# Linear attention and a mixture of experts on eight cores: the first products set ahead of the second fold, and the router's two passes and the splits behind it set in another order

## The chip, the cores and the metric

The kernel runs on the eight cores of one Trainium2 chip. Each core has five engines with queues of their own: TensorE (PE, with its weight loads as PEld), VectorE (DVE), ScalarE (ACT), GpSimd (POOL) and SyncE (SP, which here issues all loads and stores). The metric is device microseconds of the slowest core, lower is better. Times are given in us.

## The reference

One transformer block over x of shape (4, 1024, 128). Cut to what matters:

```python
xn = _layernorm(x)
# causal linear attention, 16 heads of 64
q, k, v = heads(xn @ wq.T), heads(xn @ wk.T), heads(xn @ wv.T)
phi = lambda t: exp(t @ omega.T - 0.5 * sum(t * t)) / 8      # per head
kv, ks = cumsum(phi(k) outer v), cumsum(phi(k))              # over the tokens
att = (phi(q) . kv) / (phi(q) . ks + 1e-6)
# mixture of 8 experts, hidden 192, two chosen per token
w, idx = top_k(xn @ Wr, 2);  comb = softmax(w) at idx
ffn = sum_e comb[:, e] * ((silu(xn @ W1[e]) * (xn @ W3[e])) @ W2[e])
return x + att @ wo.T + bo + ffn
```

## The kernel before

Two cores share one of the four batch rows. Each core gets eight tiles of 128 tokens: four of the prefix and four of its own. The attention part runs in twelve steps: steps 0 to 3 make the keys of the prefix tiles, then steps 4, 6, 8, 10 make keys and steps 5, 7, 9, 11 queries of the core's own tiles. Each step has two halves of 512 columns; one half is a **unit**, so there are 24 units, 0 to 23.

A unit on TensorE is `raw(u)` (keys or queries) and `project(u)` (the argument of the features), three products each, since each float32 matrix is split into a high and a low part (L992 to L994: high x high, high x low, low x high). The projection uses weights that are **folded** on the chip first: `fold(f)` multiplies wk or wq with omega (L1012); folds 0 and 1 are the halves for keys, 2 and 3 those for queries. ScalarE takes the high part of each fold from PSUM (`take_fold`), VectorE the rest (`fold_lower`). In the same way wk, wq and wv, the normalised and turned tokens x, and the FFN weights are split. Behind a unit, ScalarE squares the raw values, VectorE sums the squares by head (`norms`, L783) and forms the argument (`exponents`, L793), and ScalarE takes the exponential (`features`). Keys and queries of own tiles are turned on TensorE (`turn`, L1099) and copied to k_t by VectorE (`take_turn`, L803) or to q_t by ScalarE.

Each engine works off its own queue in the order of the code, and waits on semaphores. The products that go through PSUM before a next engine takes them share a ring of five banks; the list `order` says which product gets which bank, and TensorE waits (`take_bank`) until the product that held a bank before has been taken. The semaphores that matter here: `wk_low_ready`, `fold_low`, `x_low_ready` ahead of a unit, `folded` from TensorE to ScalarE, `gate_gap`, `gate_exp` and `gate_done` in the router.

The start: TensorE runs seven products on ones (`keep_busy(WARM_UP)`, L1124), then fold 0, turns the first two tiles, then fold 1, then unit 0. ScalarE splits both halves of wk, then takes x and the folds. GpSimd makes the low halves of wk.

The router: `gate_logits` on TensorE in step 4, the first top-1 pass on VectorE at the end of step 4 (`gate_first`), the second one step later (`gate_second`, L829 to L832), the exponential on ScalarE in step 7, the weights on VectorE in step 8 (`gate_weights`), the turn on TensorE in step 9, then a store and the broadcast loads of `expert_w` on SP. GpSimd, after sums of features and clears of `state`, splits w1, w3, wo and w2 (`split`, L456 and L458, 128x1536 or 128x896 each) and has nothing then until the first hidden block (`hid_w`, L536).

After the twelve steps eight pairs of heads and twelve blocks of the FFN are worked off together, and the result is turned and stored.

Of the kernel before, what the change touches and what calls it, by code (L numbers as in the profile page):

```python
# [7 lines left out]
def linear_attention_plus_moe(nc, x, has_prefix, omega_t, wq, wk, wq_t, wk_t, wv_t, wo_t, bo, wr, w1, w3, w2, gate_rows, out):  # L8
# [7 lines left out]
    F32, F32R = mybir.dt.float32, mybir.dt.float32r  # L16
# [11 lines left out]
    HALF = 512  # L28
    HALVES = INNER // HALF
# [15 lines left out]
    with ctx:  # L45
# [191 lines left out]

        STEPS = TILES + OWN
        UNITS = HALVES * STEPS
        FOLD_Q_STEP, GATE_STEP, GATE_TURN_STEP = 1, 4, 9  # L240

        SUM_AFTER = 3

# [42 lines left out]
            return sum(turn_engine(i) == turn_engine(j) for i in range(j + 1))  # L286

        order = [("fold", 0), ("x", 0), ("fold", 1)]
        for step in range(STEPS):  # L290
            for half in range(HALVES):
                unit = HALVES * step + half
                order += [("raw", unit), ("arg", unit)]
                order += [("v", i) for i in value_units(step)[0][half:half + 1]]
                if unit in X_BEHIND:
                    order.append(("x", X_BEHIND[unit]))
                if step == FOLD_Q_STEP:
                    order.append(("fold", HALVES + half))
            order += [("v", i) for i in value_units(step)[1]]
            if step == GATE_STEP:  # L300
                order.append(("gate", 0))
            if step == GATE_TURN_STEP:
                order.append(("gate_turn", 0))
            if step - 1 >= FIRST_OWN:
                order += [("turn", turn_index(step - 1, half)) for half in range(HALVES)]
# [34 lines left out]
        LAST_DOWN = (BLOCKS - 2, BLOCKS - 1)  # L340
        X_PART = 2
        X_PARTS = TILES // X_PART
        WARM_UP = 7

        state_after = {FIRST_OWN - 1 + t: t for t in range(OWN)}
# [93 lines left out]
        def _(pool):  # L440
# [62 lines left out]
                        pool.wait_ge(phi_summed, u - HALVES + 1)  # L503
                    nc.gpsimd.tensor_tensor(phi_sum[:, at], phi_sum[:, at], phi[:, step % 2, at], ALU.add).then_inc(phi_summed, 1)  # L504

            for half in range(HALVES):
                low_half(half, wk_raw, wk_low, wk_high, wk_high_ready, wk_low_ready)
            refine_roots(1)
            sum_features(0)
            sum_features(1)  # L510
# [6 lines left out]
            for t in range(OWN):  # L517
# [3 lines left out]
            constant(nc.gpsimd.affine_select(out=causal[:, :], in_=causal[:, :], compare_op=ALU.is_ge, fill=0.0, base=0,  # L521
                                             pattern=[[1, P]], channel_multiplier=-1))
            assert done[0] == N_CONST
            split(ffn_in[0], w1_raw, w1_low, w1_high, ffn_low_ready, 1)
            split(ffn_in[1], w3_raw, w3_low, w3_high, ffn_low_ready, 1)
            split(wo_in, wo_raw, wo_low, wo_high, wo_low_ready, 1)
# [12 lines left out]
        def _(act):  # L539
# [79 lines left out]
            def roots(g):  # L619
                ts = LN_LOTS[g]  # L620
                act.wait_ge(var_ready, g + 1)
                nc.scalar.activation(std[:, ts], var_e[:, ts], ACT.Sqrt).then_inc(std_ready, 1)
# [2 lines left out]
            act.wait_ge(consts, IDENT_CONSTS)  # L625
            nc.scalar.activation(warm[:, :], ident[:, 0:1], ACT.Sqrt)
            roots(0)
            high_half(0, wk_in, wk_raw, wk_high, wk_high_ready)
            high_half(1, wk_in, wk_raw, wk_high, wk_high_ready)
            take_x(0)  # L630
            take_fold(0)
            take_fold(1)
            for step in range(STEPS):
                u = HALVES * step
                beside, behind = value_units(step)
                square(u)
                if step == 1:
                    features(0)
                if step >= 1:
                    features(u - 1)  # L640
                for i in beside[:1]:
                    values(i)
                if step == FOLD_Q_STEP:
                    take_fold(2)
                if u in X_BEHIND:
                    take_x(X_BEHIND[u])
                if step == 2:
                    high_half(0, wq_in, wq_raw, wq_high, wq_high_ready)
                if step == 3:
                    high_half(0, wv_in, wv_full, wv_high, wv_high_ready)  # L650
                if step == PREFIX_STATE_STEP:
                    take_state(FIRST_OWN - 1, state_bank[:-1])
                square(u + 1)
                if step == 0:

                    roots(1)
                if step == 2:
                    high_half(1, wq_in, wq_raw, wq_high, wq_high_ready)
                if step == 3:
                    high_half(1, wv_in, wv_full, wv_high, wv_high_ready)  # L660
                if u + 1 in X_BEHIND:
                    take_x(X_BEHIND[u + 1])
                if step >= 1:
                    features(u)
                for i in beside[1:] + behind:
                    values(i)
                if step == FOLD_Q_STEP:
                    take_fold(3)
                if step == FIRST_OWN:
                    for i in range(HALVES):  # L670
                        take_x_phi(i)
                if step == PREFIX_STATE_STEP:
                    take_state(FIRST_OWN - 1, state_bank[-1:])
                if step > FIRST_OWN:
                    take_sums_and_turns(step - 1)
                if step == GATE_TURN_STEP - 2:

                    act.wait_ge(gate_gap, 1)
                    nc.scalar.activation(p2[:, :], gap[:, :], ACT.Exp).then_inc(gate_exp, 1)
                if step == GATE_TURN_STEP:  # L680
                    act.wait_ge(gate_turned, 1)
                    nc.scalar.activation(gate_t[:, :], psum[0:OWN * EXPERTS, bank_of(("gate_turn", 0)), 0:P],
                                         ACT.Copy).then_inc(gate_copied, 1)
# [44 lines left out]
        def _(dve):  # L728
# [39 lines left out]
            def x_lower(g):  # L768
# [2 lines left out]
                nc.vector.tensor_tensor(x_low[:, cols], psum[:, bank_of(("x", g)), 0:X_PART * P], x_high[:, cols].bitcast(F32),  # L771
                                        ALU.subtract).then_inc(x_low_ready, 1)

            def fold_lower(f):
                low_part, high_part = ((fk_low, fk_high), (fq_low, fq_high))[f // HALVES]
                at = slice(f % HALVES * HALF, (f % HALVES + 1) * HALF)
                dve.wait_ge(fold_high, f + 1)
                nc.vector.tensor_tensor(low_part[:, at], psum[:, bank_of(("fold", f)), :], high_part[:, at].bitcast(F32),
                                        ALU.subtract).then_inc(fold_low, 1)
# [67 lines left out]
            refine_roots(0)  # L847
            normal(0)
            x_lower(0)
            fold_lower(0)  # L850
            moments(1)
            fold_lower(1)
            then(moments(2))
            for step in range(STEPS):
                for half in range(HALVES):
                    u = HALVES * step + half
                    norms(u)

                    if u == 0:
                        variances(1)  # L860
                    if u == 2:
                        dve.wait_ge(roots_refined, 1)
# [14 lines left out]
                if step == GATE_STEP:  # L877
                    take_logits()
                    gate_first()
                if step == GATE_STEP + 1:  # L880
                    gate_second()
                if step == GATE_TURN_STEP - 1:
                    gate_weights()
                if step - 1 >= FIRST_OWN:
                    for half in range(HALVES):
# [96 lines left out]
        def _(pe):  # L982
# [145 lines left out]
            fold(0)  # L1128
            pe.wait_ge(consts, IDENT_CONSTS)
            turn_x(0)  # L1130
            fold(1)
            for step in range(STEPS):
                beside, behind = value_units(step)
                for half in range(HALVES):
                    u = HALVES * step + half
                    raw(u)
                    project(u)
                    for summed in sums_behind(u):
                        add_to_x_phi(summed)
                    for i in beside[half:half + 1]:  # L1140
# [211 lines left out]
```

## Time and profile before

| what | us |
|---|---|
| runs shown | 159.25, 159.48, 159.59 (median 159.48) |
| span of the profiled execution, its slowest core | 157.4 |
| spans of the eight cores | 155.5 to 157.4 |
| TensorE busy | 143.2 (91%) |
| VectorE busy | 101.5 (64%) |
| ScalarE busy | 74.4 (47%) |
| GpSimd busy | 58.6 (37%) |

The span runs from a core's first instruction to its last. The profiled execution's own time is not on its page; the median of the runs lies 2.1 above the span. A busy share is a mean over stages with different limits: the page's slices show TensorE busy nearly throughout except in the first ten us, in a gap past 50 us and at the end. The granted clock of TensorE has two levels, 1.2 and 2.4 GHz, and is shown as a share of the higher one.

### The profile page before, as it was taken

To read this page: it belongs to the slowest core of one execution; us is meant where nothing else is said; L and a number is where in the kernel's file an instruction comes from. 1 tells how busy PE (TensorE), PEld (TensorE's weight loads), DVE (VectorE), ACT (ScalarE), POOL (GpSimd) and SP (SyncE) were. 2 spreads that over 40 slices of the span, in tenths; PEclk is the share of its full clock that TensorE was granted. 3 is DMA by queue.
4 is the path that set the end of the run, shared out by engine and by line. 5 is a ranking of instruction groups with operands and counts; after the bars stand their busy time and mean duration, and the time that the engine had idled before them with its cause. 6 is when DMAs were issued, how large, how long until landed. Compare 5 with 4: busy or idle time off the path is not lost.

```text
span 157.4 us, 2447 instructions; the slowest of 8 cores (155.5 to 157.4 us)
## 1 busy us (share of the span) xinstructions
PE 143.2 (91%) x884; PEld 119.8 (76%) x884; DVE 101.5 (64%) x187; ACT 74.4 (47%) x145; POOL 58.6 (37%) x60
## 2 busy tenths in 40 slices
PE   7439999999998089999999999999999999999992
PEld 7338866676996068988988788978879797888882
DVE  1436899963659981678768766657466465656554
ACT  3234887864677025878888521324223242423110
POOL 6060287999999980000000041302233330233000
PEclk9956999999999956999999999999999999999999
DMA  3899991000000000000002365574000000000001
GB/s 99 172 271 291 330 313 75 2 4 2 2 0 4 0 0 0 0 0 0 4 15 37 78 153 134 112 188 96 0 0 4 0 4 0 0 0 4 0 0 67
DMA packets 9772, 9.68 MB, mean 62 GB/s; under 512 B 1024, under 2 KB 7968, under 8 KB 9760
## 3 DMA queue, kind: packets, MB, share of 16 engines
q1 hardware_dynamic: 9760, 9.53, 22.5%
q8 instruction: 7, 0.11, 0.3%
q14 instruction: 5, 0.04, 0.1%
HBM read 9.25 MB, written 0.28 MB: 61 GB/s over the span
## 4 chain that ended last, share of the span: by engine, by line
PE 61%; DVE 2%; issue 0%; DVEq 0%
PE psum L992 12%; PE psum L994 11%; PE psum L993 11%; PE psum L1202 9%; PE psum L1184 5%; PE psum L1195 5%; PE psum L1099 4%; PE psum L1086 2%; PE psum L1218 2%; DVE q_t L803 1%; DVE x_out L978 1%; DVE x_y L973 0%; DVE y_t L967 0%; PE psum L1281 0%; PE psum L1118 0%
## 5 line engine op out<-in xcount | busy, mean ns | idle before, releaser
L536 POOL TENSOR_TENSOR hid_w<-hid,expert_w 128x512 f32<-128x512 f32 x12 | 15.6, 1299 | 69.9 <-DVE hid L929 66.0
L783 DVE TENSOR_REDUCE half_norm<-sq 128x8 f32<-128x512 f32 x24 | 16.3, 681 | 11.3 <-ACT sq L566 11.3
L566 ACT ACTIVATE sq<-psum 128x512 f32<-128x512 f32 x24 | 14.3, 598 | 12.6 <-PE psum L994 12.2
L706 ACT ACTIVATE hid_high<-hid_w 128x512 fp32r<-128x512 f32 x12 | 7.6, 632 | 24.7 <-POOL hid_w L536 24.7
L793 DVE SCALAR_TENSOR_TENSOR arg<-half_norm,psum 128x512 f32<-128x512 f32 x24 | 16.5, 687 | 2.3 <-ACT phi L576 0.4
L576 ACT ACTIVATE phi<-arg 128x512 f32<-128x512 f32 x24 | 14.9, 626 | 2.2 <-DVE arg L793 2.1
L1202 PE MATMUL psum<-v_own,masked 128*128 128x65 f32 x128 | 15.2, 272 | 0.0
L1202 PEld LDWEIGHTS psum<-v_own,masked 128*128 128x128 f32 x128 | 14.9, 192 | 0.0
L699 ACT ACTIVATE silu<-psum 128x512 f32<-128x512 f32 x12 | 7.2, 597 | 15.0 <-PE psum L994 15.0
L929 DVE TENSOR_TENSOR hid<-psum,silu 128x512 f32<-128x512 f32 x12 | 8.3, 691 | 8.4 <-ACT silu L699 8.4
L895 DVE TENSOR_TENSOR masked<-psum,causal 128x1024 f32<-128x1024 f32 x8 | 9.8, 1224 | 5.8 <-PE psum L1184 5.7
L992 PE MATMUL psum<-wk_high,x_high 128*128 128x512 f32 x16 | 8.2, 512 | 5.3 <-DVE k_t L803 5.3
L504 POOL TENSOR_TENSOR phi_sum<-phi_sum,phi 128x512 f32<-128x512 f32 x8 | 10.2, 1289 | 3.6 <-ACT phi L576 3.6
L458 POOL TENSOR_TENSOR w_low<-w_raw,w_high 128x1536 fp32r<-128x1536 f32 x3 | 10.4, 3477 | 0.2
L992 PE MATMUL psum<-x_high,w_high 128*128 128x512 f32 x24 | 10.2, 423 | 0.0
L1184 PEld LDWEIGHTS psum<-q_t,k_t 64*128 64x128 f32 x128 | 7.9, 187 | 3.0 <-issue 2.3
L1184 PE MATMUL psum<-q_t,k_t 64*128 64x128 f32 x128 | 9.6, 286 | 0.2 <-DVE q_t L803 0.2
L994 PE MATMUL psum<-x_low,w_high 128*128 128x512 f32 x24 | 9.5, 394 | 0.0
L993 PE MATMUL psum<-x_high,w_low 128*128 128x512 f32 x24 | 9.4, 391 | 0.0
L1099 PE MATMUL psum<-ident,phi 128*128 128x128 f32 x64 | 9.2, 291 | 0.0
L992 PEld LDWEIGHTS psum<-wk_high,x_high 128*128 128x128 f32 x16 | 3.3, 203 | 7.5 <-DVE k_t L803 5.7
L1099 PEld LDWEIGHTS psum<-ident,phi 128*128 128x128 f32 x64 | 8.2, 151 | 0.8 <-issue 0.2
(150 smaller groups left out, 337.4 us busy)
## 6 DMA issues: line engine op xcount, KB each, us to landing
w_raw<-w SPq DMA_DIRECT2D x3, 768.0 KB, 11.1
expert_w<-gate_rows SPq DMA_DIRECT2D x8, 256.0 KB, 9.8
expert_w<-gate_rows SPq DMA_DIRECT2D x8, 128.0 KB, 10.5
wk_rows<-wk SPq DMA_DIRECT2D x2, 256.0 KB, 5.3
wk_raw<-wk_t SPq DMA_DIRECT2D x2, 256.0 KB, 5.6
wq_rows<-wq SPq DMA_DIRECT2D x1, 512.0 KB, 5.9
wq_raw<-wq_t SPq DMA_DIRECT2D x2, 256.0 KB, 7.1
wv_full<-wv_t SPq DMA_DIRECT2D x2, 256.0 KB, 8.6
```

Of the source, the lines that this page charges most:

```text
L458: nc.gpsimd.tensor_tensor(low_part[:, at], raw_part[:, at], high_part[:, at].bitcast(F32), ALU.subtract).then_inc(ready, 1)
L536: nc.gpsimd.tensor_tensor(hid_w[:, n % 2, :], hid[:, n % 2, :], expert_w[:, n, :], ALU.mult).then_inc(weighted, 1)
L566: nc.scalar.activation(sq[:, u % 2, :], psum[:, bank_of(("raw", u)), :], ACT.Square).then_inc(squared, 1)
L576: nc.scalar.activation(phi[:, step % 2, half * HALF:(half + 1) * HALF], arg[:, u % 2, :], ACT.Exp).then_inc(phi_ready, 1)
L783: nc.vector.tensor_reduce(half_norm[:, u % 2, :], sq[:, u % 2, :].rearrange("p (h d) -> p h d", d=HEAD), AX.X, ALU.add).then_inc(norm_read ...
L793: nc.vector.scalar_tensor_tensor(arg[:, u % 2, :].rearrange("p (h d) -> p h d", d=HEAD), half_norm[:, u % 2, :].unsqueeze(2).broadcast_to( ...
L992: mm(dst, w_high, r_high, start=begin, stop=False, skip_group_check=not (begin and end))
L993: mm(dst, w_low, r_high, start=False, stop=False, skip_group_check=not (begin and end))
L994: return mm(dst, w_high, r_low, start=False, stop=end, skip_group_check=not (begin and end))
L1099: last = nc.tensor.transpose(bank[:, i * P:(i + 1) * P], phi[:, step % 2, pair * P:(pair + 1) * P], ident[:, :])
L1184: last = mm(psum[:, SCORES.start + h, at], k_t[of_head, pair, at], q_t[of_head, pair, at], start=True, stop=True)
L1202: last = mm(part[:, h * VAL:(h + 1) * VAL], masked[:, pair % 2, h, t, :], v, start=False, stop=True, skip_group_check=True)
```

## The change

Four things change their place, and two counts.

- **The start on TensorE.** Fold 1 moves behind the first unit (`FOLD_K_UNIT = 0`), and with it its place in the ring of banks. Behind the first turn of tokens stand six products on ones (`keep_busy(FILL)`); the warm-up has eight instead of seven.
- **The start on ScalarE, VectorE, GpSimd.** ScalarE takes x first, then splits half 0 of wk, takes fold 0, splits half 1, and takes fold 1 behind the first square. The low halves of wk are made by VectorE (`wk_lower`), no longer by GpSimd. On VectorE the low part of fold 1 and the moments of the last four tiles stand behind the first `norms`.
- **The router.** `gate_second` follows `gate_first` directly in step 4, the exponential and the weights come in step 5, the turn in step 7.
- **GpSimd.** Ahead of its four splits it waits for `gate_done`.

```diff
-        FOLD_Q_STEP, GATE_STEP, GATE_TURN_STEP = 1, 4, 9
+        FOLD_Q_STEP, GATE_STEP, GATE_TURN_STEP = 1, 4, 7
+        FOLD_K_UNIT = 0
...
-        order = [("fold", 0), ("x", 0), ("fold", 1)]
+        order = [("fold", 0), ("x", 0)]
...
                 order += [("raw", unit), ("arg", unit)]
+                if unit == FOLD_K_UNIT:
+                    order.append(("fold", 1))
...
-        WARM_UP = 7
+        WARM_UP, FILL = 8, 6
...
-            for half in range(HALVES):
-                low_half(half, wk_raw, wk_low, wk_high, wk_high_ready, wk_low_ready)
             refine_roots(1)
...
             assert done[0] == N_CONST
+            pool.wait_ge(gate_done, 1)
             split(ffn_in[0], w1_raw, w1_low, w1_high, ffn_low_ready, 1)
...
             roots(0)
+            take_x(0)
             high_half(0, wk_in, wk_raw, wk_high, wk_high_ready)
+            take_fold(0)
             high_half(1, wk_in, wk_raw, wk_high, wk_high_ready)
-            take_x(0)
-            take_fold(0)
-            take_fold(1)
             for step in range(STEPS):
...
                 square(u)
+                if step == 0:
+                    take_fold(1)
...
-                if step == GATE_TURN_STEP - 2:
+                if step == GATE_STEP + 1:
...
+            def wk_lower(half):
+                at = slice(half * HALF, (half + 1) * HALF)
+                dve.wait_ge(wk_high_ready, half + 1)
+                nc.vector.tensor_tensor(wk_low[:, at], wk_raw[:, at], wk_high[:, at].bitcast(F32),
+                                        ALU.subtract).then_inc(wk_low_ready, 1)
+
...
             x_lower(0)
+            wk_lower(0)
             fold_lower(0)
+            wk_lower(1)
             moments(1)
-            fold_lower(1)
-            then(moments(2))
...
                     if u == 0:
+                        fold_lower(1)
+                        then(moments(2))
                         variances(1)
...
                     gate_first()
+                    gate_second()
                 if step == GATE_STEP + 1:
-                    gate_second()
-                if step == GATE_TURN_STEP - 1:
                     gate_weights()
...
             turn_x(0)
-            fold(1)
+            keep_busy(FILL)
...
                     project(u)
+                    if u == FOLD_K_UNIT:
+                        fold(1)
```

How the order of instructions changes, at three places. The new program's line numbers are some ten higher than those of before.

TensorE at the start, from fold 0 on, before (psum is the bank ring, ident the identity, xn the normalised tokens, wk_high and wk_low the split key weights, fk_high and fk_low the folded ones):

```order
L1012 MATMUL psum<-omega_d,wk_rows 128x128 [waits wk_rows0_in,omega_in]
L1012 MATMUL psum<-omega_d,wk_rows 128x128 x3
L1000 MATMUL psum<-ident,xn 128x128 [waits xn_ready,consts]
L1000 MATMUL psum<-ident,xn 128x128
L1012 MATMUL psum<-omega_d,wk_rows 128x128 [waits wk_rows1_in]
L1012 MATMUL psum<-omega_d,wk_rows 128x128 x3
L992 MATMUL psum<-wk_high,x_high 128x512 [waits wk_low_ready,x_low_ready]
L993 MATMUL psum<-wk_high,x_low 128x512
L994 MATMUL psum<-wk_low,x_high 128x512
L992 MATMUL psum<-fk_high,x_high 128x512 [waits fold_low]
```

And now:

```order
L1022 MATMUL psum<-omega_d,wk_rows 128x128 [waits wk_rows0_in,omega_in]
L1022 MATMUL psum<-omega_d,wk_rows 128x128 x3
L1010 MATMUL psum<-ident,xn 128x128 [waits xn_ready,consts]
L1010 MATMUL psum<-ident,xn 128x128
L1134 MATMUL psum<-causal 128x128 x6
L1002 MATMUL psum<-wk_high,x_high 128x512 [waits wk_low_ready,x_low_ready]
L1003 MATMUL psum<-wk_high,x_low 128x512
L1004 MATMUL psum<-wk_low,x_high 128x512
L1002 MATMUL psum<-fk_high,x_high 128x512 [waits fold_low]
L1003 MATMUL psum<-fk_high,x_low 128x512
L1004 MATMUL psum<-fk_low,x_high 128x512
L1022 MATMUL psum<-omega_d,wk_rows 128x128 [waits wk_rows1_in]
```

Six products on ones have taken the place of fold 1, which comes behind the three products of the first argument.

VectorE at the start, from the low part of the first tokens on, before (stats are the moments, arg is the first argument):

```order
L771 TENSOR_TENSOR x_low<-psum,x_high 128x256 [waits x_high_ready]
L778 TENSOR_TENSOR fk_low<-psum,fk_high 128x512 [waits fold_high]
L739 BN_STATS stats<-x_in_s 128x6 [waits x1_in]
L739 BN_STATS stats<-x_in_s 128x6
L778 TENSOR_TENSOR fk_low<-psum,fk_high 128x512 [waits fold_high]
L739 BN_STATS stats<-x_in_s 128x6 [waits x2_in]
L739 BN_STATS stats<-x_in_s 128x6 x3
L783 TENSOR_REDUCE half_norm<-sq 128x8 [waits squared,ve]
```

And now:

```order
L774 TENSOR_TENSOR x_low<-psum,x_high 128x256 [waits x_high_ready]
L780 TENSOR_TENSOR wk_low<-wk_raw,wk_high 128x512 [waits wk_high_ready]
L787 TENSOR_TENSOR fk_low<-psum,fk_high 128x512 [waits fold_high]
L780 TENSOR_TENSOR wk_low<-wk_raw,wk_high 128x512 [waits wk_high_ready]
L742 BN_STATS stats<-x_in_s 128x6 [waits x1_in]
L742 BN_STATS stats<-x_in_s 128x6
L792 TENSOR_REDUCE half_norm<-sq 128x8 [waits squared]
L787 TENSOR_TENSOR fk_low<-psum,fk_high 128x512 [waits fold_high]
L742 BN_STATS stats<-x_in_s 128x6 [waits x2_in]
L742 BN_STATS stats<-x_in_s 128x6 x3
```

Two subtractions for wk have come in, and the second fk_low and the last four moments stand behind the first reduction.

VectorE at the end of step 5, where the turned keys k_t are copied, before (pick, second and gap belong to the router's second pass):

```order
L829 SCALAR_TENSOR_TENSOR logits<-first,logits 128x32
L812 TENSOR_REDUCE top<-logits 128x4 [waits ve]
L813 TENSOR_TENSOR pick<-logits,top 128x32 [waits ve]
L814 TENSOR_TENSOR pick<-pick,rank 128x32 [waits ve]
L815 TENSOR_REDUCE best<-pick 128x4 [waits ve]
L816 TENSOR_TENSOR second<-pick,best 128x32 [waits ve]
L832 TENSOR_TENSOR gap<-top 128x4 [waits ve]
L803 COPY k_t<-psum 128x4x128 [waits turn_psum] x2
```

And now, at the same place (p is the exponential's result and its inverse sum):

```order
L846 TENSOR_SCALAR best<-p 128x4 [waits gate_exp]
L847 RECIPROCAL p<-best 128x4 [waits ve]
L848 TENSOR_TENSOR best<-p 128x4 [waits ve]
L849 TENSOR_TENSOR first<-first,p 128x32 [waits ve]
L850 TENSOR_TENSOR second<-second,best 128x32 [waits ve]
L851 TENSOR_TENSOR pick<-first,second 128x32 [waits ve]
L812 COPY k_t<-psum 128x4x128 [waits turn_psum] x2
```

The second pass has gone from in front of the copies to step 4, and the weights have come there, with a wait for ScalarE.

## Rows read from the trace of the kernel before

**Rows 1.** Spans of the cores: core, span, mean granted TensorE clock.
```profile
core 0: 157.4 us, clock 0.957
...
core 3: 156.8 us, clock 0.977
```

**Rows 2.** Page, granted clock in 40 slices of 3.93 us, in tenths of 2.4 GHz.
```profile
PEclk9956999999999956999999999999999999999999
```

**Rows 3.** Waits of core 0: who waited, for whom, us, times, longest.
```profile
PE psum L992 <- DVE k_t L803: 5.3, 1, 5.3
```

**Rows 4.** Timeline, core 0, VectorE and GpSimd: start, us, engine, line, operation [idle before].
```profile
47.20 3.49 POOL L458 TENSOR_TENSOR w_low<-w_raw,w_high 128x1536 fp32r<-128x1536 f32 x1
...
47.42 3.31 DVE L813 TENSOR_TENSOR pick<-logits,top 128x32 f32<-128x32 f32 x1
...
55.06 1.27 DVE L803 COPY k_t<-psum 128x512 f32<-128x512 f32 x2
...
55.20 3.47 POOL L458 TENSOR_TENSOR w_low<-w_raw,w_high 128x1536 fp32r<-128x1536 f32 x1
...
56.26 0.67 DVE L783 TENSOR_REDUCE half_norm<-sq 128x8 f32<-128x512 f32 x1
```

**Rows 5.** Timeline, core 0: cover for the moved work, and small operations.
```profile
44.85 0.69 DVE L783 TENSOR_REDUCE half_norm<-sq 128x8 f32<-128x512 f32 x1 [2.52 <-ACT sq L566]
...
46.46 1.95 ACT L604 ACTIVATE state<-psum 64x195 f32<-64x195 f32 x6 [0.16 <-PE psum L1086]
...
73.16 0.19 DVE L842 TENSOR_TENSOR pick<-first,second 128x32 f32<-128x32 f32 x1
...
90.31 1.30 POOL L536 TENSOR_TENSOR hid_w<-hid,expert_w 128x512 f32<-128x512 f32 x1 [31.64 <-DVE hid L929]
```

**Rows 6.** Timeline, core 0, TensorE: first products of units 12, 15, 16, 19.
```profile
48.17 0.48 PE L992 MATMUL psum<-wk_high,x_high 128*128 128x512 f32 x1
...
63.11 0.39 PE L992 MATMUL psum<-wq_high,x_high 128*128 128x512 f32 x1
...
67.05 0.48 PE L992 MATMUL psum<-wk_high,x_high 128*128 128x512 f32 x1
...
73.50 0.39 PE L992 MATMUL psum<-wq_high,x_high 128*128 128x512 f32 x1
```

**Rows 7.** Timeline, core 3, TensorE: first products of units 12 and 15.
```profile
47.96 0.48 PE L992 MATMUL psum<-wk_high,x_high 128*128 128x512 f32 x1
...
62.49 0.39 PE L992 MATMUL psum<-wq_high,x_high 128*128 128x512 f32 x1
```

**Rows 8.** Timeline, core 3: the start.
```profile
1.06 3.36 PE L1124 MATMUL psum<-causal 128*128 128x128 f32 x14 [1.06 <-POOL causal L461]
...
8.13 2.07 PE L1012 MATMUL psum<-omega_d,wk_rows 128*128 128x128 f32 x8 [3.71 <-DMA omega_d<-omega_t]
...
10.67 0.38 ACT L553 ACTIVATE x_high<-psum 128x256 fp32r<-128x256 f32 x1 [0.20 <-PE psum L1000]
...
12.65 0.60 ACT L559 ACTIVATE fk_high<-psum 128x512 fp32r<-128x512 f32 x1 [1.11 <-PE psum L1012]
...
13.29 0.69 DVE L778 TENSOR_TENSOR fk_low<-psum,fk_high 128x512 fp32r<-128x512 f32 x1 [0.63 <-ACT fk_high L559]
...
13.89 0.86 DVE L739 BATCH_NORM_STATS2 stats<-x_in_s 128x6 f32<-128x128 f32 x4
...
16.02 0.69 DVE L793 SCALAR_TENSOR_TENSOR arg<-half_norm,psum 128x512 f32<-128x512 f32 x1
...
16.19 0.39 PE L992 MATMUL psum<-fk_high,x_high 128*128 128x512 f32 x1
...
21.31 0.50 PE L992 MATMUL psum<-wk_high,x_high 128*128 128x512 f32 x1
```

**Rows 9.** Timeline, core 0, TensorE: the second fold.
```profile
10.24 2.07 PE L1012 MATMUL psum<-omega_d,wk_rows 128*128 128x128 f32 x8 [3.67 <-DMA wk_rows<-wk]
```

**Rows 10.** Stretch of core 0: PE, PEld, DVE, ACT, POOL busy (count), clock, DMA.
```profile
4.00:7.00 3.00, 1.72 (x12) 1.22 (x11) 1.56 (x8) 0.22 (x2) 0.10 (x1) 1.00 0.83 176
```
## The prediction

> **What bounds the kernel now.** I read the spans of the cores first [rows 1]: core 0 ends last with 157.4 us, core 3 has 156.8. The sum is made against this execution; the median of the shown runs, 159.48, lies 2.1 above its span, and I add that 2.1 at the end. Then the granted clock over the span [rows 2]: it is at its upper level (2.4 GHz) except in slices 2 and 3 and in slices 14 and 15, where it is at or near 1.2 GHz. Then TensorE's waits [rows 3]: one large wait in the stage with the projections, 5.3 us for the copy of k_t on VectorE (L803). Cold slices 14 and 15 follow it. Last, the timeline around it [rows 4]: the copy starts at 55.06 because VectorE's second top-1 pass of the router is in front of it in its queue, and that pass crawls. Its L813, 32 elements per partition, takes 3.31 us and ends at 50.73; GpSimd's split of a FFN weight (L458), which began just before it, ends at 50.69. An operation of the same kind and size takes 0.19 with GpSimd quiet [rows 5]. So TensorE waits for VectorE, and VectorE for GpSimd's splits, without a semaphore between the last two.
>
> **Part 1: the router in one piece, the splits behind it.** The second pass (seven operations) moves one step earlier, directly behind the first, and GpSimd's four splits wait for gate_done. With GpSimd held, seven operations cost 7 x 0.2 = 1.4 us, in a place where VectorE idles anyway: it waits 2.52 for a square in the next step [rows 5]. If that cover were gone, these 1.4 would come on the arguments of step 5; nothing shows them needed so early.
>
> What is late next? The weights of the router now stand ahead of the k_t copy, and they wait for ScalarE's exponential, which stands behind six copies of the state: these end at 46.46 + 1.95 = 48.41 [rows 5], the exponential of four columns takes 0.2 as other small operations do, so 48.6. Six small operations at 0.2 end at 49.9, and the first of the two copies (1.27 for both [rows 4]) at 50.55. TensorE needs it at 55.06 + 0.64 - 5.3 = about 50.4. So about 0.2 of the 5.3 is left as a wait.
>
> The price of stall and cold clock together is read from equal sets of products. On core 0 the first product of unit 12 starts at 48.17, that of unit 15 at 63.11: 14.94. Units 16 to 19, the same work without a stall, take 73.50 - 67.05 = 6.45 [rows 6]. Gain on core 0: 14.94 - 6.45 - 0.2 = 8.3, of which some 3.2 is clock. On core 3: 62.49 - 47.96 = 14.53 [rows 7], so 14.53 - 6.65 = 7.9. From unit 16 on TensorE shows no wait to speak of and everything shifts.
>
> Two moves I cost at nothing. The splits now run some 18 us beside VectorE's normal work: the k_t copies (1.27 for two) and the reduction at 56.26 (0.67) ran beside the split that began at 55.20 without being held [rows 4]; GpSimd then idles 31.64 us until its next work [rows 5], and since the splits move some 9 us later and the rest some 8 earlier, half of that cover is left. If VectorE were held after all, each held operation would cost up to 3.5. The turn of the gate moves from step 9 to step 7 and starts the loads of the expert weights two steps earlier, about 10 us; SP's queue holds nothing else there, and its wait for the later blocks stays. The bank ring shifts by one place for two steps, and the bank's copy on ScalarE stands where the exponential stood.
>
> A rule of the Trainium skill bears here (SBUF — State Buffer, section SBUF: two separate sides): VectorE and GpSimd share a port pair that one instruction locks to its end, against VectorE operations with two SBUF inputs or in a two-port mode. The end of L813 within 0.04 of the split's end agrees [rows 4]. Were every VectorE operation locked out, the later splits would give the stall back (159); the row of the reduction speaks against that.
>
 The cores with early loads do better, but the last core sets the time.
>
> Before: turned tokens at 10.67, second fold, then unit 0; the second product of unit 2 (arg 2) starts at 16.19, with TensorE dense up to it [rows 8]. (A unit is half a step: three products for the raw keys or queries, three for the argument. Arg 2 is the argument's part of unit 2.)
>
> After: six fillers behind the turn, from 10.4. Seven such products took 3.36 at the start [rows 8], so 0.45 each, tails overlapping: 2.7, to 13.1. Meanwhile ScalarE takes x (0.38, to 11.05), the first high half of wk (0.6, to 11.65) and the first fold (0.6, to 12.25): before, the high halves were done while it waited for the turn, now they stand behind it. VectorE subtracts wk_low 0 (0.69 as the fold's low part at 13.29, since GpSimd does nothing then; at worst double) to 12.4 and fk_low 0 to 13.1. So unit 0 starts its first products at 13.1 (fillers) and its second at 13.8, each three products at 0.23. Without fillers it would be 12.4: they cost up to 0.7 here. The second fold follows at 14.5 and ends at 15.55 (half of 2.07). From here a chain over three engines: ScalarE's high part 0.60 to 16.2, VectorE's low part 0.69 to 16.95, and now behind it in VectorE's queue, no longer beside the folds, the moments of the last four tiles, 0.86, to 17.8. From there to the end of the first argument it took 16.71 - 14.75 = 1.96 before [rows 8], with the norms (0.69) between, which are now done earlier: 1.3. So the first argument ends at 19.1. The ring of banks, turned by one place since the second fold comes later in it, gives that argument's bank to arg 2 now. So arg 2 starts at 19.15 instead of 16.19: **2.9 later**. From arg 2 to unit 4 (21.31) the order is as before, and from unit 4 TensorE is dense, so nothing gives this back.
>
> Core 0 had its second rows of wk only at 10.24, after 3.67 of waiting [rows 9]; there the new order fills that wait and its gain lies between 0 and 3.67. The same chain with its earlier loads gives about 1.4, since arg 2 again waits for the first argument.
>
> The sum. Core 3: 156.8 + 2.9 - 7.9 = 151.8. Core 0: 157.4 - 1.4 - 8.3 = 147.7. Core 3 is last: 151.8 + 2.1 = **153.9 us**.
>
> **The rivals.**
>
> The start costs nothing: the loads land earlier on the late cores or the clock rises during the fillers. Then core 0 with 157.4 - 8.3 + 2.1 = 151.2, down to 149.8 with its 1.4. For it: landing times differ between cores of one execution; core 0 had its first fold done by 7 us [rows 10], core 3 began it at 8.13 [rows 8]. Against: the issue order of the loads is unchanged, and one late core is enough. Chance 0.22.
>
> The clock falls in the start. The new order leaves TensorE two waits of nearly 1 us close together, ahead of arg 1 (15.95 to 17.0) and arg 2 (18.4 to 19.15). On core 0 the clock fell in slice 2 [rows 2] after a stretch in which it was busy for 1.72 of 3.00 us [rows 10] and before loads came; the new waits are shorter but two. The fall behind the stall cost 3.2 on core 0; here VectorE is partly the bound, so 1.7 to 3.2: 155.6 to 157.1. Chance 0.16. The Trainium skill (TensorE: Matmul & The Clock Gate, section A second HAM failure mode: psum-queue depth-cycling) says that short idles between groups while banks cycle can make the clock oscillate. If it held here, the time would be this rival's.
>
> The stall stays in part: the exponential or the second pass is later than I think, or meets GpSimd's sums of the features. Each microsecond beyond 0.2 is one of TensorE's: 155 to 156. Chance 0.06.
>
> Slower than before: the low clock of the start does not end. If it held from the second fold through unit 4 and on, every microsecond of work would take two; from 5.6 us of work done at 1.2 GHz beyond my sum the whole gain is spent (153.9 + 5.6), and units 1 to 4 hold about that much. Before, each cold stretch ended within two slices [rows 2], against it. 160 to 163, chance 0.04.
>
> **How the numbers follow.** Forecast 0.52 (153 to 155.2), no cost at the start 0.22, fallen clock 0.16, part of the stall 0.06, slower 0.04. The range 150.6 to 156.6 takes in the forecast, most of the first rival, most of the second and the third. A measurement of this kernel can tell about 0.2% from no change. Faster 0.95, same 0.01, slower 0.04.
>
> **What would show it.** Right: no TensorE wait for k_t over 0.5 us, small router operations at 0.2 us, the clock at its upper level through units 12 to 15, and 6.5 us from unit 12 to unit 15. On late cores arg 2 starts near 19 and unit 4 near 24; a core other than 0 ends last. Wrong: unit 4 at or before 21.5 on all cores (first rival), granted clock down between 15 and 24 (second), or k_t again behind slow router operations.

## The result and the profile after

| | before | after |
|---|---|---|
| median of the runs | 159.53 | **153.58** (152.93 to 154.43) |
| ratio, 95% interval | | **0.9654** [0.9621, 0.9687] |
| span of the profiled execution | 157.4 (core 0) | 151.3 (core 2), the run 152.97 |
| TensorE busy | 143.2 (91%) | 143.2 (95%) |

(Before and after here are of one comparison on one chip.) All medians in this document are of all runs, while the ratios leave out a run in which the cores of one die had a lower clock and one that lies over 1.5% above the fastest of its kernel. The change takes 3.5% off. TensorE has the same busy time, but not in the same places. From unit 12 to unit 16 it was busy for 13.58 of 18.88 on core 0 before, and now is for 10.79 of 10.89 on core 2: the wait went, and with it the slow products behind it. Up to unit 4 it was busy for 16.02 of 21.64, and now is for 18.95 of 23.63: the start has grown. The rows below are of the changed kernel and stand in the order of the groups ahead of the prediction. First the spans and clocks of its cores, answering to [rows 1]:

```profile
core 0: 148.2 us, clock 0.997
...
core 2: 151.3 us, clock 1.000
core 3: 150.5 us, clock 1.000
```

Now two cores whose omega landed late end last, and core 0, which ended last before, is 3 us ahead of them. The granted clock in 40 slices, from the page, answers to [rows 2]:

```profile
PEclk9999999999999999999999999999999999999999
```

The fall in slices 14 and 15 is gone. TensorE's waits on core 2 (who waited, for whom, total, times, longest) answer to [rows 3]:

```profile
PE psum L1022 <- DMA omega_d<-omega_t: 2.4, 1, 2.4
...
PE psum L1002 <- DVE fk_low L787: 0.7, 1, 0.7
PE psum L1002 <- DVE arg L802: 0.5, 1, 0.5
```

The 5.3 for k_t has gone from the list. Two waits are new, and both belong to the start: for the second fold's low part and for the first argument. The timeline of core 2 where the keys are copied answers to [rows 4, 5] (start, us, engine, line, operation, idle before):

```profile
43.07 0.19 DVE L822 TENSOR_TENSOR pick<-logits,top 128x32 f32<-128x32 f32 x1
...
48.37 1.95 ACT L606 ACTIVATE state<-psum 64x195 f32<-64x195 f32 x6 [0.16 <-PE psum L1096]
50.34 0.20 ACT L682 ACTIVATE p<-gap 128x4 f32<-128x4 f32 x1
...
50.58 0.17 DVE L846 TENSOR_SCALAR best<-p 128x4 f32<-128x4 f32 x1 [2.36 <-ACT p L682]
...
51.75 1.28 DVE L812 COPY k_t<-psum 128x512 f32<-128x512 f32 x2
...
51.96 1.47 POOL L459 CAST w_high<-w_raw 128x1536 fp32r<-128x1536 f32 x1 [9.46 <-issue]
53.52 3.50 POOL L461 TENSOR_TENSOR w_low<-w_raw,w_high 128x1536 fp32r<-128x1536 f32 x1
...
53.72 0.69 DVE L802 SCALAR_TENSOR_TENSOR arg<-half_norm,psum 128x512 f32<-128x512 f32 x1
...
84.15 1.29 POOL L538 TENSOR_TENSOR hid_w<-hid,expert_w 128x512 f32<-128x512 f32 x1 [14.08 <-DVE hid L939]
```

The operation that took 3.31 beside a split takes 0.19. GpSimd stands idle for 9.46, splits beside VectorE's arguments, which keep their 0.69, and still idles 14.08 ahead of its next work. The first products of units 12, 15, 16 and 19 on core 2 answer to [rows 6, 7]:

```profile
50.08 0.48 PE L1002 MATMUL psum<-wk_high,x_high 128*128 128x512 f32 x1
...
56.92 0.39 PE L1002 MATMUL psum<-wq_high,x_high 128*128 128x512 f32 x1
...
60.97 0.47 PE L1002 MATMUL psum<-wk_high,x_high 128*128 128x512 f32 x1
...
67.43 0.39 PE L1002 MATMUL psum<-wq_high,x_high 128*128 128x512 f32 x1
```

Unit 12 to unit 15 takes 6.84 (6.84 to 6.87 by core, before 13.5 to 14.9), unit 16 to unit 19 still 6.46. Last the start of core 3, answering to [rows 8]:

```profile
7.37 2.08 PE L1022 MATMUL psum<-omega_d,wk_rows 128*128 128x128 f32 x8 [2.52 <-DMA omega_d<-omega_t]
...
9.66 1.98 PE L1134 MATMUL psum<-causal 128*128 128x128 f32 x12
11.68 0.47 PE L1002 MATMUL psum<-wk_high,x_high 128*128 128x512 f32 x1
...
13.13 1.05 PE L1022 MATMUL psum<-omega_d,wk_rows 128*128 128x128 f32 x8
...
15.60 0.51 PE L1002 MATMUL psum<-fk_high,x_high 128*128 128x512 f32 x1 [0.71 <-DVE fk_low L787]
...
17.74 0.50 PE L1002 MATMUL psum<-fk_high,x_high 128*128 128x512 f32 x1 [0.48 <-DVE arg L802]
...
22.99 0.50 PE L1002 MATMUL psum<-wk_high,x_high 128*128 128x512 f32 x1
```

The products on ones at 9.66 are the six fillers. The last two rows are arg 2 and unit 4. The first fold began 0.76 earlier than on core 3 before, and unit 4 came 1.68 later.

### The profile page after: what moved, and what is told of

It reads as the page before. It is cut to its first block, busy times and chain, and to the rows that moved or that the text cites. A ratio compares the mean times of both kernels' runs of the same rounds, so it can differ in the third digit from the quotient of the medians.

```text
span 151.3 us, 2473 instructions; the slowest of 8 cores (148.2 to 151.3 us)
## 1 busy us (share of the span) xinstructions
PE 143.2 (95%) x898; PEld 120.1 (79%) x898; DVE 96.1 (64%) x189; ACT 74.0 (49%) x145; POOL 56.2 (37%) x58
## 4 chain that ended last, share of the span: by engine, by line
PE 61%; DVE 2%; issue 0%; DVEq 0%
PE psum L1002 12%; PE psum L1004 11%; PE psum L1003 11%; PE psum L1214 9%; PE psum L1196 5%; PE psum L1207 5%; PE psum L1109 4%; PE psum L1096 2%; PE psum L1230 2%; DVE q_t L812 1%; DVE x_out L988 1%; DVE x_y L983 1%; DVE y_t L977 0%; PE psum L1293 0%; PE psum L1128 0%
## 5 line engine op out<-in xcount | busy, mean ns | idle before, releaser
L578 ACT ACTIVATE phi<-arg 128x512 f32<-128x512 f32 x24 | 14.9, 627 | 2.5 <-DVE arg L802 2.2
L1214 PEld LDWEIGHTS psum<-v_own,masked 128*128 128x128 f32 x128 | 14.9, 192 | 0.0
L606 ACT ACTIVATE state<-psum 64x195 f32<-64x195 f32 (+1 forms) x24 | 7.5, 310 | 2.4 <-PE psum L1081 1.9
L1207 PE MATMUL psum<-state,q_t 128*128 128x130 f32 x64 | 8.6, 277 | 0.0
L946 DVE TENSOR_TENSOR hid_low<-hid_w,hid_high 128x512 fp32r<-128x512 f32 x12 | 8.2, 682 | 0.4 <-ACT hid_high L709 0.4
L1109 PE MATMUL psum<-ident,phi 128*128 128x128 f32 x64 | 8.3, 272 | 0.0
```

Source lines behind the costliest of these rows:

```text
L578: nc.scalar.activation(phi[:, step % 2, half * HALF:(half + 1) * HALF], arg[:, u % 2, :], ACT.Exp).then_inc(phi_ready, 1)
L1109: last = nc.tensor.transpose(bank[:, i * P:(i + 1) * P], phi[:, step % 2, pair * P:(pair + 1) * P], ident[:, :])
L1207: mm(part, q_t[:, pair, t * P:(t + 1) * P], state[:, t, pair * PAIR_VAL:(pair + 1) * PAIR_VAL], start=(t % 2 == 0), stop=False, skip_group ...
L1214: last = mm(part[:, h * VAL:(h + 1) * VAL], masked[:, pair % 2, h, t, :], v, start=False, stop=True, skip_group_check=True)
```

## The experiments

Nine kernels were run; each is compared with the kernel before on the same chip. In the table "old" and "new" are the state before and after the change; ratios are to the kernel before. Differences between two changed kernels are taken from the medians, in part across chips; taken from the ratios they come out up to 0.6 us otherwise (e7 apart, see there).

| kernel | start | router | GpSimd held | median us | ratio, 95% |
|---|---|---|---|---|---|
| e1_router_only | old | new | yes | 152.43 | 0.9549 [0.9507, 0.9591] |
| e2_start_only | new | old | no | 160.58 | 1.0052 [1.0015, 1.0089] |
| e3_hold_only | old | old | yes | 151.52 | 0.9496 [0.9458, 0.9534] |
| e4_no_hold | new | new | no | 163.25 | 1.0206 [1.0156, 1.0256] |
| e5_no_fill | new, no fillers | new | yes | 155.03 | 0.9742 [0.9706, 0.9777] |
| e7_fold_back | new, old fold order | new | yes | 152.99 | 0.9525 [0.9462, 0.9589] |
| e9_fold_move | old, new fold order | new | yes | 154.38 | 0.9705 [0.9664, 0.9747] |
| e8_hold_warm16 | old, 16 warm-up products | old | yes | 150.36 | 0.9436 [0.9394, 0.9478] |
| e10_after_warm16 | new, 16 warm-up products | new | yes | 152.23 | 0.9540 [0.9498, 0.9582] |

### The two parts apart

e1 makes the second half of the change alone, e2 the first half alone, e3 only the line that holds GpSimd, e4 the whole change without that line.

```diff
# e3: the kernel before and one line (e1: this and the router's steps as in the change)
             assert done[0] == N_CONST
+            pool.wait_ge(gate_done, 1)
             split(ffn_in[0], w1_raw, w1_low, w1_high, ffn_low_ready, 1)
# e4: the changed kernel without it
-            pool.wait_ge(gate_done, 1)
```

> The kernel before with the router in one piece and GpSimd held, and the start as it was. Theory (the router half brings about 8 us and the start costs the late cores about 2 of it): the slowest core of before, 157.4, less 8.3, plus 2.1: about 151.2 us, so 2 us below the full change. Rival (the start costs nothing or helps): 153.6 us or above, no better than the full change.

> The new start alone, with the router and GpSimd's splits as before. Theory: arg 2 and unit 4 come 2 to 3 us later on cores whose omega lands late, the stall of 5.3 us stays: about 161 us. Rival (the start helps or is neutral): 158 to 159.5 us.

> The kernel before with one added line: GpSimd waits for gate_done (still in step 8) ahead of its splits. The router stays in its old places. Theory (the second pass is slow only because of GpSimd's splits): its operations take 0.2 us each, it is done before the turned keys are there, no stall; about 151.2 us, as the run with the whole router half. Rival (what matters is that the second pass stands in front of the copy of k_t in VectorE's queue): the stall stays and the time is 158 us or more.

> The full change without GpSimd's wait for gate_done. Theory: the second pass, now in step 4, meets the splits of w1 and w3, its two-input operations wait for their ends, and the arguments of step 5 stand behind it: a wait of several us on TensorE comes back, 158 to 162 us. Rival (the earlier place alone is enough): 153.6 us.

**e1 and e2.** The new start alone is slower by 0.5% [0.15, 0.89]; its stall stays at 5.3 for k_t. The router and the wait alone give 152.43, a larger gain than the whole change has: the new start takes 1.15 back. The theory holds for e2 (160.58, where about 161 was expected). For e1 its direction holds and its size does not: 152.43 is 1.2 above its number.

**e3.** The one line alone is the best of the four, 151.52, 0.3 above the theory's 151.2. The timeline of its slowest core, core 0, at the router's second pass, which still stands ahead of the k_t copy:

```profile
47.53 0.19 DVE L814 TENSOR_TENSOR pick<-logits,top 128x32 f32<-128x32 f32 x1
...
48.43 0.16 DVE L833 TENSOR_TENSOR gap<-top 128x4 f32<-128x4 f32 x1
48.88 1.29 DVE L804 COPY k_t<-psum 128x512 f32<-128x512 f32 x2 [0.29 <-PE psum L1100]
...
65.84 1.47 POOL L456 CAST w_high<-w_raw 128x1536 fp32r<-128x1536 f32 x1 [24.38 <-issue]
...
83.86 1.27 POOL L537 TENSOR_TENSOR hid_w<-hid,expert_w 128x512 f32<-128x512 f32 x1
```

VectorE now waits for TensorE before the copy, not the reverse, with the whole pass in front of it. So the place of the pass in VectorE's queue was not the cause; the splits beside it were. Unit 12 to unit 15 takes 6.45 on all eight cores, with no rest. The price is GpSimd's cover: it waits 24.38, and its last split ends at 83.91, right ahead of its next work. Nothing is left there.

**e4.** The opposite case: a short router and no hold. Waits and timeline of its slowest core, core 3:

```profile
PE psum L1095 <- ACT state L605: 6.9, 1, 6.9
```

```profile
44.52 0.19 DVE L820 TENSOR_REDUCE top<-logits 128x4 f32<-128x32 f32 x1
44.74 3.29 DVE L821 TENSOR_TENSOR pick<-logits,top 128x32 f32<-128x32 f32 x1
48.07 1.37 DVE L822 TENSOR_TENSOR pick<-pick,rank 128x32 f32<-128x32 f32 x1
49.47 0.19 DVE L823 TENSOR_REDUCE best<-pick 128x4 f32<-128x32 f32 x1
49.69 3.24 DVE L824 TENSOR_TENSOR second<-pick,best 128x32 f32<-128x32 f32 x1
...
44.53 3.46 POOL L461 TENSOR_TENSOR w_low<-w_raw,w_high 128x1536 fp32r<-128x1536 f32 x1
47.93 1.46 POOL L459 CAST w_high<-w_raw 128x1536 fp32r<-128x1536 f32 x1
49.47 3.42 POOL L461 TENSOR_TENSOR w_low<-w_raw,w_high 128x1536 fp32r<-128x1536 f32 x1
...
55.19 0.63 ACT L577 ACTIVATE phi<-arg 128x512 f32<-128x512 f32 x1 [8.04 <-DVE arg L801]
```

The held operations end at 48.03, 49.44 and 52.93; GpSimd's at 47.99, 49.39 and 52.89. The pass now stands one step earlier, in front of two arguments; ScalarE waits 8.04 for them, its copies of the state stand behind that, and TensorE waits 6.9 for the copies. The granted clock, from the page of e4, falls in slices 13 and 14:

```profile
PEclk9999999999999759999999999999999999999999
```

So the router in one piece needs the wait: without it the whole change is some 2% slower than before, and the 163.25 lies above the range that was expected.

### The start taken apart

```diff
# e5: the changed kernel without the fillers
-        WARM_UP, FILL = 8, 6
+        WARM_UP, FILL = 8, 0
# e7: the changed kernel, second fold back ahead of unit 0 (on VectorE and ScalarE as well)
             keep_busy(FILL)
+            fold(1)
...
-                    if u == FOLD_K_UNIT:
-                        fold(1)
# e9: e1 with the second fold behind unit 0 (on VectorE and ScalarE as well), nothing else
             turn_x(0)
-            fold(1)
...
+                    if u == 0:
+                        fold(1)
# e8: e3 with a longer warm-up; e10: the changed kernel with the same
-        WARM_UP = 7
+        WARM_UP = 16
```

Whether TensorE runs at its upper or its lower rate in the start is read from its products here: a fold takes 1.05 to 1.16 at the upper rate and up to 2.08 at the lower one, and products of 512 columns start 0.23 or 0.43 apart.

> The changed kernel without its six fillers behind the first turn (keep_busy gets 0). Theory, from the prediction: on a late core the fillers push the first product back by 0.7 us at most, so its first unit starts 4.0 us after the first fold instead of 4.3 to 4.7, unit 4 starts 15.0 to 15.7 us after the first fold instead of 15.6 (core 3) and 16.4 (core 2), and the median is 152.9 to 153.6 us. Rival: the fillers buy the clock. Then without them unit 0, the second fold and unit 1 of a late core run at the lower rate (products 0.43 us apart, not 0.23), unit 4 starts 17 us or more after the first fold, and the median is 154.5 us or more.

> The changed kernel with the second fold put back ahead of unit 0, on all engines; the fillers, the weights' low halves on VectorE, the router in one piece and GpSimd's wait stay. Theory: the loss in the start is the order, a second fold whose result is waited for behind unit 0. Then on a late core (first fold at 7 us or later, at 2.08 us) unit 4 starts 12.9 to 14.0 us after the first fold, as in the kernel before (13.2 on its core 3), instead of 15.6 to 16.4, and the median is 151.0 to 152.5 us. Rival: the low halves on VectorE and the fillers cost it; then it stays at 15 us or more and at 153.2 to 154 us.

> The kernel with the router in one piece and GpSimd's wait on the start of the kernel before (152.4 us), and of the new start only the order: the second fold behind unit 0 on TensorE, ScalarE and VectorE. No fillers, seven warm-up products, the weights' low halves on GpSimd. Theory: the order alone makes the loss; on a late core unit 4 starts 15 us or more after the first fold (13.2 to 13.6 with the second fold ahead), and the median is 153.2 to 154.2 us. Rival: the order is free and fillers or low halves make the loss: 13.2 to 14 us, and 152.0 to 152.7 us.

**e5** went the rival's way: 155.03, 1.45 worse than with the fillers. TensorE on its slowest core, core 3 (timeline, from unit 0 to unit 4):

```profile
12.23 0.76 PE L1002 MATMUL psum<-wk_high,x_high 128*128 128x512 f32 x1 [1.81 <-DVE wk_low L780]
...
13.64 0.63 PE L1002 MATMUL psum<-fk_high,x_high 128*128 128x512 f32 x1
14.07 0.63 PE L1003 MATMUL psum<-fk_high,x_low 128*128 128x512 f32 x1
...
14.92 1.85 PE L1022 MATMUL psum<-omega_d,wk_rows 128*128 128x128 f32 x8
...
25.58 0.50 PE L1002 MATMUL psum<-wk_high,x_high 128*128 128x512 f32 x1
```

Products start 0.43 apart (13.64 to 14.07), where the changed kernel's first argument has 0.23, and the second fold takes 1.85, not 1.05. From the first fold (7.91) to unit 4 it is 17.67, against 15.62 and 16.40 on the late cores of the changed kernel. Unit 0 does not come earlier: it starts 4.32 after the fold, as on core 3 with fillers (4.31), now waiting for wk_low. On core 2 it is 4.72. So the fillers delay unit 0 by 0 to 0.4 on these cores, and are worth 1.45 in all. What they bring is the upper rate behind them.

**e9.** The order alone brings 152.43 to 154.38: 1.95. On its slowest core, core 0 or 4 (both 151.7), the first fold begins early, at 5.42 and 5.43, and unit 4 only at 23.97 and 24.02. The waits of core 4:

```profile
PE psum L995 <- DVE x_low L775: 2.6, 1, 2.6
...
PE psum L995 <- DVE fk_low L782: 0.6, 1, 0.6
PE psum L995 <- DVE arg L797: 0.5, 1, 0.5
```

The 2.6 ahead of unit 0 is where the second fold used to run; behind it unit 0 and the second fold (1.91) run at the low rate, and the two waits for the second fold's chain follow. The theory holds, the time being 0.2 above its range. Its 15 us on late cores could not be read, as no first fold was late in that execution. With the fold move its copy, its split and four moments; how the 1.95 is shared between them was not taken apart.

**e7** does not settle much. Its median, 152.99, lies between the two ranges that were expected. Its ratio, 0.9525, rests on three of its six runs (150.80, 151.24 and 152.76); with the two of 153.2 taken in, the mean is 152.25, 0.957 of the kernel before, and the gain over the changed kernel shrinks from 2.1 to 1.3. The profiled execution was the fastest of them (cores 146.9 to 149.1) and had no first fold after 6.79, so the time from a late fold to unit 4 could not be read. That the old fold order is better is likely from it, how much is open.

> The kernel before with the one line of GpSimd's wait (151.5 us) and 16 warm-up products instead of 7. Theory: a late core's start is long because its first fold and the products behind it run at the lower rate; with 9 more warm-up products TensorE is at the upper rate when omega lands. The first fold of a late core takes 1.05 to 1.16 us instead of 2.08, unit 4 starts some 12 us after it instead of 13.2 to 13.6, and the median is 150.0 to 150.9 us. Rival: what a late core waits for in the start are the folds' copies and splits on the other engines, or the clock has fallen again by the time omega lands; the median stays at 151.2 to 151.8 us. If the warm-up itself reaches past the landing on early cores, their first fold moves from 5.2 to about 6.6 us, which the late cores still exceed.

> The changed kernel with 16 warm-up products ahead of omega instead of 8, so that TensorE is at the upper rate when omega lands; all else, the six fillers and the second fold behind unit 0 too, stays. Theory: the order costs even at the upper rate, since the second fold's copy and split stand between unit 0 and unit 1's argument (a late core at 1.06 us a fold: unit 4 some 14.0 to 14.6 us after the first fold, as on core 4 of the changed kernel, where it is 14.5; 12.2 to 13.0 in the kernel with the wait, the old order and 16 products). Median 151.8 to 152.8 us. Rival: the low rate of the first products was the whole loss of the new start; then unit 4 comes 12.2 to 13.2 us after the first fold and the median is 150.2 to 151.2 us.

**e8** is the fastest version, 5.6% below the kernel before and some 2% below the changed one (150.36 to 153.58). TensorE on its slowest core, core 5:

```profile
1.06 6.79 PE L1125 MATMUL psum<-causal 128*128 128x128 f32 x32 [1.06 <-POOL causal L461]
7.69 1.11 PE L1013 MATMUL psum<-omega_d,wk_rows 128*128 128x128 f32 x8
...
10.75 1.16 PE L1013 MATMUL psum<-omega_d,wk_rows 128*128 128x128 f32 x8 [1.73 <-DMA wk_rows<-wk]
```

Both folds run at the upper rate. The cores whose first fold begins at 7.39 or later reach unit 4 between 12.15 and 13.40 after it. What TensorE still waits for on core 5 is the second rows. They are not alone: x_low, which unit 0 needs too, ends only at 11.45 there, as ScalarE had waited until 9.41 for wk ahead of its copy of x, so earlier rows alone would bring unit 0 (11.66) forward by 0.2 at most (an estimate from these times). The price is on the cores with early loads: the longer warm-up ends at 7.85 here, and no first fold of e8 began before 6.33, where the earliest before began at 5.09.

**e10** gave 152.23 and 14.4 to 14.5 from the first fold to unit 4 on all eight cores: the theory's numbers. At the upper rate the new start still costs some 1.5 (152.23 less 150.36, of which 0.4 is the price of the router's new place, see below). That is the new start as a whole, since fillers and low halves on VectorE differ from e8 too. Its slowest core, core 4, shows the same two waits behind unit 0:

```profile
15.40 0.50 PE L1002 MATMUL psum<-fk_high,x_high 128*128 128x512 f32 x1 [0.71 <-DVE fk_low L787]
...
17.54 0.50 PE L1002 MATMUL psum<-fk_high,x_high 128*128 128x512 f32 x1 [0.47 <-DVE arg L802]
```

## Why the prediction was right, and where it was not

**The cause of the stall: right.** "TensorE waits for VectorE, and VectorE for GpSimd's splits" is shown by e3, where the splits alone move and the stall goes, and by e4, where the pass alone moves and the stall comes back elsewhere.

**The gain: right in kind, the rest of the wait too small.** The prediction left 0.2 of the wait, so 6.65 from unit 12 to unit 15; measured are 6.84, a rest of 0.4. The step that was mis-sized is the one on the weights ahead of the k_t copy. Its order of events is in the rows: copies of the state, exponential 0.20, six small operations, copy. The exponential follows 0.02 after the copies, as worked out. Unit 13 starts at 52.49 on core 2, some 0.25 after unit 12's last product (at 52.01, products being 0.23 apart) would let it. In the list of all waits of core 2 TensorE's weight loads show what held it:

```profile
PEld psum L1002 <- DVE k_t L812: 0.5, 1, 0.5
```

So the wait itself is near the 0.2 that was worked out. The other 0.14, which the sum left out, goes into the slower products just behind that pause: unit 13 to unit 14 takes 2.97, against 2.83 in e3. e1, with the old start, has the same 6.85, and e3, which differs from e1 in the router's steps alone, has 6.45: the rest is the price of the router's new place.

**The later splits cost nothing: right.** The arguments, reductions and copies beside them keep their durations. The Trainium skill (SBUF — State Buffer, section SBUF: two separate sides) limits the lock to VectorE operations with two SBUF inputs or in a two-port mode. The 0.69 of the argument, which reads PSUM beside a 3.50 split, and the 3.29 of L821 in e4 agree with it.

**The start: the chain was right, its effect on the time about half.** The forecast put arg 2 at 11.02 after the late core's first fold and unit 4 at 16.1 (21.31 + 2.96 - 8.13). Core 2 shows 11.14 and 16.40, core 3 10.37 and 15.62. Both waits stand where they were put, though smaller (0.71 and 0.48, where 1.05 and 0.75 were worked out); the moments stand ahead of the argument, and a late core ends last. But "2.9 later" compared it with one late core of one execution. In the medians the new start costs 1.15 (e1 to the whole change), by their ratios 1.7, and 0.8 by e2's ratio. The old start has a bad case of its own, which the prediction did not price: in e1 core 4 began its first fold at 8.46, ran at the low rate up to unit 1, waited 0.9 for the second rows, and reached unit 4 only at 24.04. That the sum came out only 0.3 above the median all the same is luck, as the other side was short too: router and wait alone gain 7.0 (159.41 to 152.43) where 7.9 to 8.3 a core were counted on.

**The fillers: wrong in sign.** "they cost up to 0.7 here" counted only what they delay. The working went on to count unit 0 and the second fold at the upper rate and did not ask what brought it about; e5 shows that the fillers do, as the products and the second fold are slow without them. With the fillers left out the time is 1.45 longer. This is the term that the sum had with the wrong sign.

**The rivals.** "The start costs nothing" falls: six cores reach unit 4 by 21.34, but cores 2 and 3 need 23.63 and 22.99. "The clock falls in the start" does not show in the profiled execution, where the two waits of 0.71 and 0.48 stand and the clock stays at 1.000; in two of the other three runs some cores have a mean of 0.988 or 0.989, so a short fall there is not excluded. The oscillation that the Trainium skill warns of (TensorE: Matmul & The Clock Gate, section A second HAM failure mode: psum-queue depth-cycling) does not show there. The stall did not stay in part beyond the 0.4. The slower case did not come; what would have made the kernel slower was not the clock of the start but the wait on GpSimd left out (e4).

**The 2.1 between span and median.** In the four runs of after the time lies 1.67 to 1.79 above the longest span. So the 2.1 held 0.3 to 0.4 of the spread between executions. Held against the profiled execution alone, the forecast of 151.8 for the span was 0.5 too high; its late folds began at 7.23 and 7.37, not at 8.13.

## What to carry to other kernels

When a small operation takes as long as a large one on another engine and ends with it, move or hold the large one first, and only that; here one line gave more than the whole change (151.52 to 153.58). Before work is pushed behind a unit to fill a wait at the start, look which engine's chain then ends in front of the next unit, and try to keep TensorE at its upper rate up to the first product instead: nine more warm-up products were worth 1.2 (151.52 to 150.36). A hold spends the cover of the engine held: in e3 GpSimd's last split ends just as its next work begins.

## What the runs showed of the hardware

- VectorE was also held by GpSimd's cast, which reads one tensor: L822 in e4 took 1.37 and ended 0.05 after the cast. Reductions between the held operations took 0.19 beside the same splits. An operation on one small tensor was held too: `best<-p`, four elements, took 2.37 in e4 and ended 0.03 after the split beside it. With GpSimd quiet it takes 0.17 (50.58 in the rows of the result):

```profile
57.41 3.45 POOL L461 TENSOR_TENSOR w_low<-w_raw,w_high 128x1536 fp32r<-128x1536 f32 x1
...
58.52 2.37 DVE L845 TENSOR_SCALAR best<-p 128x4 f32<-128x4 f32 x1 [1.99 <-ACT p L681]
```

- The recorded clock does not show every slow stretch: on core 3 of the changed kernel it reads 1.00 from 4 to 12 us, and yet the fold at 7.37 takes 2.08 there, where the one at 13.13 takes 1.05. The distance between products is the safer witness at the start.
- When omega lands differs by core and by execution: in one execution each, first folds began between 4.99 and 7.37 in the changed kernel, between 5.26 and 8.46 in e1. A start has to be judged by medians, not by one core.
